# A graph network's decoder product in three fp32r products, and a new order of work where the last feed-forward layer begins

### What does this kernel compute?

```python
def _L0_gnn_ref(x, edge_index, edge_weight, wenc, benc, wdec, bdec, conv_weight, lin_weight):
    h = jax.nn.sigmoid(x @ wenc.T + benc)
    h2 = h @ conv_weight
    msgs = h2[src] * edge_weight[:, None]
    agg = jax.ops.segment_sum(msgs, dst, num_segments=x.shape[0])
    hout = agg + h @ lin_weight.T
    return hout @ wdec.T + bdec            # the decoder: 1250x500 @ 500x1024

def _L0_ffn_ref(lhs, rhs):                 # rows and columns scaled to int8, integer product
    acc = jax.lax.dot_general(q_lhs, q_rhs, ...)
    return acc.astype(jnp.float32) * lhs_scale * rhs_scale

def _L1_gnn_ref(emotions_feat, W1, b1, Wg, bg, row, col):
    x1 = emotions_feat @ W1 + b1
    for k in range(4):                     # tanh attention over the edges, gnn = gnn + agg
        ...
    return jnp.concatenate([x1, gnn], axis=1)

def _L1_ffn_ref(x, W_r, W_k, W_v, mu_r, mu_k):
    x_prev = jnp.concatenate([jnp.zeros((B, 1, C), x.dtype), x[:, :-1, :]], axis=1)
    xr = mu_r * x + (1.0 - mu_r) * x_prev
    xk = mu_k * x + (1.0 - mu_k) * x_prev
    r = jax.nn.sigmoid(xr @ W_r)
    return r * (jnp.square(jax.nn.relu(xk @ W_k)) @ W_v)
```

### What was edited?

The decoder multiplies high and low parts, as the attention and the feed-forward layer do: ScalarE rounds `houtT` and `wdec` to fp32r, VectorE takes the differences, and TensorE does three products of 512 columns in place of one in float32. The groups of the linear product and of the product with the edge matrix become 500, 500 and 250 columns (they were 418, 416, 416), so that each group holds whole tiles. The decoder waits for the groups that its tile reads, and for its PSUM banks. Three tiles of x are staged ahead of the decoder instead of five; the int8 matrices change places in SBUF.

At the begin of the feed-forward layer GpSimd adds the states of tiles 5 to 7 between its last splits of the attention matrices, and those of tiles 8 and 9 after the splits of weight blocks 2 and 3. The rounding of weight block 2 moves ahead of ScalarE's copies, the new states of tiles 8 and 9 move behind VectorE's mixes, the turning goes ahead of source 7, and the second mix's rounding of block 0 goes behind the first gates.

```diff
+TILES = [(0, 4), (4, 4), (8, 2)]
+NODES = [(t0 * TN, cnt * TN) for t0, cnt in TILES]
-STATE_AT = {16: 0, 17: 1, 18: 2, 19: 3, 25: 4}
-THIRD_AT = 5
+STATE_AT = {16: 0, 17: 1, 18: 2, 19: 3, 25: 4, 26: 5, 27: 6, 28: 7}
+TURN_AT = 7
-STAGED = 5
+STAGED = 3
...
@@ gpsimd, the end of the last step
+            pool.wait_ge(ln_out, 3 * NT + HT)
+            for i in (2, 3):
+                low_weights(i, i % 2, weights(0, i))
             for t in range(len(STATE_AT), NT):
                 add_state(t)
-
-            for i in (2, 3):
-                low_weights(i, i % 2, weights(0, i))
@@ vector
+            def low_hout(a):
+                m, i = divmod(a, 3)
+                t0, cnt = TILES[i]
+                dve.wait_ge(hout_hi_set, a + 1)
+                nodes = slice(t0 * TN, (t0 + cnt) * TN)
+                dve.tensor_tensor(hout_lo[0:TN, m, nodes].rearrange("p (t n) -> p t n", n=TN),
+                                  houtT[:, m, nodes].rearrange("p (t n) -> p t n", n=TN),
+                                  hout_hi[0:TN, t0:t0 + cnt, m, :].bitcast(F32), ALU.subtract).then_inc(hout_lo_set, 1)
+
+            def low_wdec(k):
+                dve.wait_ge(wdec_hi_set, k + 1)
+                dve.tensor_tensor(wdec_lo[0:TN, k, :], wdec[:, k, :], wdec_hi[k][0:TN, :].bitcast(F32),
+                                  ALU.subtract).then_inc(wdec_lo_set, 1)
...
             dve.reciprocal(inv_row, rs_row).then_inc(rscale, 1)
+            for a in range(7):
+                low_hout(a)
             for a in range(7, 3 * MB):
                 hout(a)
+                if a - 7 < MB:
+                    low_wdec(a - 7)
+                low_hout(a)
...
                 mix(m)
                 if m:
                     low_mix(m - 1)
-                if m == 1:
-                    new_state(STEPS - 1, 2)
             low_mix(KD - 1)
+            new_state(STEPS - 1, 2)
@@ scalar
+            def high_hout(a):
+                m, i = divmod(a, 3)
+                t0, cnt = TILES[i]
+                act.wait_ge(hout_set, a + 1)
+                act.activation(hout_hi[0:TN, t0:t0 + cnt, m, :],
+                               houtT[:, m, t0 * TN:(t0 + cnt) * TN].rearrange("p (t n) -> p t n", n=TN),
+                               ACT.Copy).then_inc(hout_hi_set, 1)
+
+            def high_wdec(k):
+                if k == 0:
+                    act.wait_ge(ld_dec, LANDED)
+                    act.wait_ge(counts_set, NT + 1)
+                    act.wait_ge(rmax, KD)
+                act.activation(wdec_hi[k][0:TN, :], wdec[:, k, :], ACT.Copy).then_inc(wdec_hi_set, 1)
+
+            for a in range(7):
+                high_hout(a)
+            for k in range(MB):
+                high_wdec(k)
+            for a in range(7, 3 * MB):
+                high_hout(a)
...
                 elif i == 2:
-                    act.wait_ge(slot_free, NM)
+                    act.wait_ge(lo_set, NM)
...
+            high_weights(2)
             for c in range(HT):
                 half_copy(c)
...
                 mix_term(m)
                 if m:
                     high_mix(m - 1)
-                if m == THIRD_AT:
-                    high_weights(2)
...
                     mix_term((2 * half + 1) * KD + d)
-                    if d == 0:
-                        if half == 0:
-                            act.wait_ge(x3_ready, NT)
-                        else:
-                            act.wait_ge(block_mm, 2 * BLOCKS)
-                    high_mix((2 * half + 1) * KD + d)
-                    if half == 0 and d == 0:
+                    if d == 0 and half == 0:
                         high_weights(3)
+                    elif d == 0:
+                        act.wait_ge(block_mm, 2 * BLOCKS)
+                        high_mix((2 * half + 1) * KD)
+                    else:
+                        high_mix((2 * half + 1) * KD + d)
...
+                    if d == 0 and half == 0:
+                        act.wait_ge(x3_ready, NT)
+                        high_mix(KD)
@@ tensor, linear product and product with the edge matrix
-                        c0, cn = COLS[g]
+                        c0, cn = NODES[g]
...
-                c0, cn = COLS[i]
+                c0, cn = NODES[i]
@@ tensor, decoder
-            pe.wait_ge(ld_dec, LANDED)
-            pe.wait_ge(hout_set, 3 * MB)
+            pe.wait_ge(wdec_lo_set, MB)
             for t in range(NT):
+                for i, (first_tile, _) in enumerate(TILES):
+                    if t == first_tile:
+                        pe.wait_ge(hout_lo_set, 3 * (MB - 1) + i + 1)
                 for h in range(2):
                     if t >= 2:
                         pe.wait_ge(dec_out, 2 * (t - 2) + h + 1)
+                    else:
+                        pe.wait_ge(hout_set, 3 * MB - 3 + 2 * t + h)
+                    col = slice(h * HALF, (h + 1) * HALF)
                     for k in range(MB):
-                        last = pe.matmul(bank(2 * (t % 2) + h), houtT[:, k, t * TN:(t + 1) * TN],
-                                         wdec[:, k, h * HALF:(h + 1) * HALF], start=(k == 0), stop=(k == MB - 1))
+                        high, low = hout_hi[0:TN, t, k, :], hout_lo[0:TN, k, t * TN:(t + 1) * TN]
+                        w_high, w_low = wdec_hi[k][0:TN, col], wdec_lo[0:TN, k, col]
+                        for j, (lhs, rhs_k) in enumerate(((high, w_high), (high, w_low), (low, w_high))):
+                            last = pe.matmul(bank(2 * (t % 2) + h), lhs, rhs_k,
+                                             start=(k == 0 and j == 0), stop=(k == MB - 1 and j == 2))
                     last.then_inc(dec_mm, 1)
...
-                    if (k, g, s, d) == (STEPS - 1, 2, NT - LATE, 0):
+                    if (k, g, s, d) == (STEPS - 1, 2, TURN_AT, 0):
                         turn_first_half()
```

More of the change, by code:

```diff
@@ L164, in build @@
         h2 = tiles(o_a, NT, EMB)
-        qT = at(o_a, NT * KD * TN // 2, 128).bitcast(BF16).rearrange("p (t k n) -> p t k n", t=NT, k=KD)
+        qR = at(o_a, KD * D // 2, 128).bitcast(BF16).rearrange("p (k n) -> p k n", k=KD)
         counts16 = at(NT * PADN, NT * N // 2).bitcast(I16).rearrange("p (s n) -> p s n", n=N)
@@ L174, in build @@
         houtT = tiles(o_b, MB, N)
+        hout_lo = own("hout_lo", o_b, [128, MB, N])
         state = own("state", o_b, [128, NT, H], F32)[0:TN]
@@ L179, in build @@
         wdec = tiles(o_c, MB, D)
+        wdec_lo = own("wdec_lo", o_c, [128, MB, D])
         m_scratch = own("m_scratch", o_c, [128, RING, 4 * TN], F32)
@@ L186, in build @@
         hT = tiles(o_d, MB, N)
-        qR = at(o_d, KD * D // 2, 128).bitcast(BF16).rearrange("p (k n) -> p k n", k=KD)
+        hout_hi = own("hout_hi", o_d, [128, NT, MB, TN])
+        qT = at(o_d, NT * KD * TN // 2, 128).bitcast(BF16).rearrange("p (t k n) -> p t k n", t=NT, k=KD)
         o_e = aligned(o_d + NT * H)
@@ L196, in build @@
         b1_row = at(o_e, H)
+        o_wdec = [NT * PADN + NT * N // 2 + (STAGED + k) * D for k in range(MB - 1)] + [o_e + D]
+        wdec_hi = [own(f"wdec_hi{k}", o, [128, D]) for k, o in enumerate(o_wdec)]
+        assert o_wdec[MB - 2] + D <= o_a
         tmp = [at(o_e + D + b * H, H) for b in range(2)]
@@ L240, in build @@
         prod = [at(o_prod + b * HN, HN, 128) for b in range(2)]
-        o_third = aligned(o_c + 4 * HN)
+        o_third = o_c
         o_w = [aligned(o_prod + 2 * HN), aligned(o_f + 2 * D + 2 * HN - D), o_third + D]
@@ L261, in gate_bank, with gate_at @@
             return bank((4 if half == 0 and d < 2 else 0) + 2 * (d % 2) + g, n, 128)
+        def gate_at(d):
+            return (d + KD // 2) % KD
         def weights(half, d):
@@ L268, in build @@
         assert o_xop[1] + 2 * KD * HP <= SPLIT and aligned(o_mixt + 2 * HN) + D <= o_xl
-        assert o_third + 2 * D <= o_c + KD * HN <= o_mixt and o_xl + (KD + 1) * HP <= o_f
+        assert o_third + 2 * D <= o_c + KD // 2 * HN <= o_hi and o_c + KD * HN <= o_mixt and o_xl + (KD + 1) * HP <= o_f
         assert o_mixed + HP <= NT * PADN + NT * N // 2 + (NT - LATE) * H
@@ L347, in build @@
         mm, mm_out, hout_set = sem("mm"), sem("mm_out"), sem("hout_set")
+        hout_hi_set, hout_lo_set, wdec_hi_set, wdec_lo_set = (sem("hout_hi_set"), sem("hout_lo_set"),
+                                                              sem("wdec_hi_set"), sem("wdec_lo_set"))
         dec_mm, dec_out, xb_ready = sem("dec_mm"), sem("dec_out"), sem("xb_ready")
@@ L1040, in _ @@
                         dve.tensor_tensor(prod[n % 2][:, c0:c0 + cn], bank(2 * (d % 2) + g, cn, 128),
-                                          gates[:, d, c0:c0 + cn], ALU.mult).then_inc(prod_set, 1)
+                                          gates[:, gate_at(d), c0:c0 + cn], ALU.mult).then_inc(prod_set, 1)
                     if d:
@@ L1287, in _ @@
                     mix_term((2 * half + 1) * KD + d)
-                    if d == 0:
-                        if half == 0:
```

(15 more changed lines are left out.)

### Where does the old version spend its time?

One profiled execution on the slowest core, in us unless ns is written; L12 is line 12 of the kernel. 1 busy time (PEld: TensorE's weight loads), 2 busy tenths in 40 slices (PEclk: granted clock), 3 DMA queues, 4 the chain that ended last, 5 costly groups with the idle time before them and its releaser, 6 DMA issues.

```text
span 1180.1 us, 16793 instructions
## 1 busy us (share of the span) xinstructions
PE 1135.1 (96%) x5732; PEld 862.5 (73%) x5732; DVE 723.2 (61%) x1453; ACT 528.8 (45%) x1022; POOL 423.8 (36%) x394
## 2 busy tenths in 40 slices
PE   5899999999999899999999999998999999999997
PEld 3566556555444455567778788776999998999997
DVE  7788778866077867775585774857642346542222
ACT  8766667520057510263453454536643425543310
POOL 2133333471454011154344354464333332333331
PEclk9999999989999999999999999999999999999999
DMA  8100100243132200010000000010122221222235
GB/s 234 53 1 1 36 6 32 72 124 87 44 98 88 98 1 1 18 53 1 1 18 1 1 1 1 1 36 1 54 77 84 62 65 55 89 71 73 83 92 159
DMA packets 20516, 61.10 MB, mean 52 GB/s; under 512 B 2580, under 2 KB 6229, under 8 KB 20445
## 3 DMA queue, kind: packets, MB, share of 16 engines
q1 hardware_dynamic: 20445, 60.18, 17.0%
HBM read 55.06 MB, written 5.12 MB: 51 GB/s over the span
## 4 chain that ended last, share of the span: by engine, by line
PE 65%; issue 18%; POOL 8%; DVE 5%; ACT 2%; DMA 0%; POOLq 0%; DVEq 0%; SPq 0%; ACTq 0%
PE ps L1568 14%; PE ps L1619 14%; PE ps L1487 6%; PE ps L1464 6%; PE ps L1441 5%; PE ps L1375 5%; PE ps L1359 4%; POOL m_lo L537 3%; PE ps L1387 3%; PE ps L1394 3%; POOL w_lo L542 3%; POOL arena_high L503 2%; PE ps L1478 2%; PE ps L1361 1%; PE ps L1348 1%
## 5 line engine op out<-in xcount | busy, mean ns | idle before, releaser
L1619 PE MATMUL ps<-x_hi,w_hi 128*128 128x314 f32 (+1 forms) x736 | 227.5, 309 | 0.2
L1619 PE MATMUL ps<-x_hi,w_lo 128*128 128x314 f32 (+1 forms) x736 | 225.8, 307 | 0.0
L1619 PE MATMUL ps<-x_lo,w_hi 128*128 128x314 f32 (+1 forms) x736 | 225.4, 306 | 0.0
L542 POOL TENSOR_TENSOR w_lo<-w_raw,w_hi 128x1024 fp32r<-128x1024 f32 x48 | 115.5, 2407 | 228.8 <-ACT w_hi L1193 227.5
L537 POOL TENSOR_TENSOR m_lo<-m_scratch,m_hi 125x500 fp32r<-125x500 f32 (+1 forms) x120 | 132.4, 1113 | 158.7 <-ACT m_hi L1202 158.5
L1568 PE MATMUL ps<-g_hi,m_hi 125*125 125x512 f32 x400 | 162.1, 405 | 5.3 <-POOL m_lo L537 5.3
L1568 PE MATMUL ps<-g_lo,m_hi 125*125 125x512 f32 x400 | 160.3, 401 | 0.0
L1568 PE MATMUL ps<-g_hi,m_lo 125*125 125x512 f32 x400 | 159.3, 398 | 0.0
L1619 PEld LDWEIGHTS ps<-x_hi,w_hi 128*128 128x128 f32 x736 | 138.8, 189 | 0.6 <-POOL w_lo L542 0.6
L1619 PEld LDWEIGHTS ps<-x_lo,w_hi 128*128 128x128 f32 x736 | 139.0, 189 | 0.0
L1619 PEld LDWEIGHTS ps<-x_hi,w_lo 128*128 128x128 f32 x736 | 138.8, 189 | 0.0
(11 more groups left out here) (176 smaller groups left out, 1865.9 us busy)
## 6 DMA issues: line engine op xcount, KB each, us to landing
w_raw<-in_W_ffn SPq DMA_DIRECT2D x48, 512.0 KB, 3.5
arena_high<-in_x SPq DMA_DIRECT2D x10, 448.0 KB
arena_high<-in_rhs SPq DMA_DIRECT2D x8, 512.0 KB, 3.5
arena_low<-in_rhs SPq DMA_DIRECT2D x8, 512.0 KB, 3.8
arena_low<-in_x SPq DMA_DIRECT2D x1, 2240.0 KB
arena_low<-in_x SPq DMA_DIRECT2D x5, 448.0 KB
out_x<-arena_low SPq DMA_DIRECT2D x1, 2240.0 KB
arena_low<-in_W SPq DMA_DIRECT2D x1, 2048.0 KB, 8.5
```

The costliest lines, as they stand in the source:

```text
L542: pool.tensor_tensor(w_lo[b][:], w_raw[raw][:], w_hi[b][:].bitcast(F32), ALU.subtract).then_inc(w_lo_set, 1)
L1619: last = pe.matmul(bank(2 * b + g, cn, 128), lhs[w_at][:, w], rhs_s[operand][:, k, c0:c0 + cn], start=(k == 0 and j == 0), stop=(k == KD - ...
```

### What were the times without the change?

| what | before |
|---|---|
| median of three runs | 1182.12 us |
| the profiled execution's time | 1183.7 us |
| its span | 1180.1 us |
| TensorE busy | 1135.1 us (96%) |
| VectorE, ScalarE, GpSimd busy | 723.2, 528.8, 423.8 us |
| mean granted TensorE clock | 0.989 |
| TensorE busy, 341.5 to 410 us (decoder) | 63.82 of 68.5 us |
| VectorE and ScalarE busy there | 55.17 and 47.35 us |
| TensorE busy, 805 to 831 us (last sums, turning, first blocks) | 21.05 of 26 us |
| TensorE busy, 846 to 1000 us (feed-forward layer) | 152.48 of 154 us |
| edge chunks added by VectorE, 120 to 180 us (beside products of 500 columns) | 50 in 60 us |
| edge chunks added, 200 to 220 us (beside products of 416 or 418 columns) | 20 in 20 us |

### What did the forecast say?

The prediction took TensorE to bound the kernel nearly everywhere, with VectorE nearly the bound in the decoder. Its terms, 12 + 0.9 - 2 + 5 = 16 us saved, gave 1166 us, range 1160 to 1173.

### What happened to the run time?

The edit saved 0.93% of the run time.

The changed kernel took 1169.47 us, the median of five runs (1167.67 to 1174.24); the kernel before, timed beside it, 1181.34 us. The ratio is 0.9907, with a 95% interval from 0.9882 to 0.9931: by it 11 us faster, between 8.1 and 13.9 (the two medians lie 11.9 us apart). The profiled execution's span is 1167.2 us against 1180.1.

The account below looks back on a forecast made before the run.

Parts of the forecast that it names:

- Three fp32r products cost less than one in float32: Decoder: 24 fp32r products of 512 columns at 0.233 us cost 5.59 us a tile, 1.33 less, 13.3 over ten tiles.
- I expect a period of 6.1 us, and 12 us saved: Decoder: VectorE needs 6.02 us a tile, TensorE 5.59 and 0.44; 12 us saved where the int8 layer begins.
- The decoder starts sooner: Decoder's start: 0.9 us sooner, since it no longer waits for the last group's addition.
- The new column groups cost the edge stage 2 us: Linear product's 48 edge chunks: 32 grow to 1.2 us, 16 need some 0.9; 1 to 4 us lost, 2 likely.
- The feed-forward layer's begin gives 5 us and "TensorE is full behind it": Feed-forward layer's begin: first blocks 4.5 us sooner, earlier turning perhaps 0.5; TensorE full behind, so it reaches the end.
- The first two weight blocks: Feed-forward layer's begin: 18.3 us for 13.8 us of products; they should run nearly back to back, 4.5 us sooner.
- norms and turning: Feed-forward layer's begin: the earlier turning gives perhaps 0.5 us more, as ScalarE's copies now wait for GpSimd's last split.

### Why was the prediction right, and where its terms were off?

The forecast was 16 us faster, 1166 us in a range of 1160 to 1173; 1169.47 us and 11 us faster were measured (ratio 0.9907, 0.9882 to 0.9931), inside the range. Two terms were too good by 4 and by 3 us or more, and the range was wide enough for both. The main cause of the outcome is the decoder: with the decoder's part of the change alone the kernel took 1169.58 us, as much as with all of it (1169.47). With the part at the feed-forward layer's begin alone it took 1179.6 us, ratio 0.9994 (0.9984 to 1.0004), no gain that can be told from noise.

- **Three fp32r products cost less than one in float32: right.** The forecast took 0.233 us for each product of 512 columns from the attention, 5.59 us a tile. The trace has 24 of them in 5.62 us, where the float32 tile took 6.92 (16 instructions of 0.433 us).
- **"I expect a period of 6.1 us, and 12 us saved": the term that was mis-sized.** The decoder went from 72.6 to 64.5 us, 8.1 saved. The forecast saw that VectorE's tile is as long as TensorE's, but took VectorE's time from one tile of the kernel before (6.02 us), in which the norm took 0.96 us, and no time for longer meetings with GpSimd. In the kernel before seven norms of the decoder had met GpSimd and taken up to 2.01 us, and it cost nothing, for VectorE then waited that much less for TensorE: 0.28 us behind the norm of 2.01, 1.49 us behind one of 0.81. Without that slack they count. A norm of VectorE takes 0.81 us alone, and took 2.87 and 2.82 where a GpSimd instruction of 2.41 us had begun just before it: it ended 0.55 us behind GpSimd. With GpSimd's work beside the decoder cut to 8 columns all norms took 0.81 us and the decoder 60.3 us, 12.3 less than before, which is the forecast's number. So 4.2 us went to this contention, which the forecast named at the feed-forward layer but not in the decoder, where the same pair of engines meets. The Trainium skill, "SBUF — State Buffer", section "Who interferes with whom", states it as a rule: a VectorE instruction in a two-port mode, which a float32 `tensor_scalar` within SBUF can enter, and a GpSimd instruction hold a shared pair of ports for their whole length, and whichever starts first blocks the other. By that rule the trace agrees, in both directions: a GpSimd multiplication that began behind a norm took 2.93 us instead of 2.41. The same section of the Trainium skill says that a VectorE instruction with at most one input in SBUF, outside the two-port modes, does not contend with GpSimd; the trace agrees here too: VectorE's addition of PSUM and SBUF stayed at 0.69 us while a GpSimd instruction ran (354.82 to 357.23 us).
- **The decoder starts sooner: right.** Forecast 0.9 us; at the full clock the edge matrix product took 87.5 us with the old groups and 86.1 with the new, 1.4 less.
- **The new column groups cost the edge stage 2 us: right, and a little less.** From the first linear product to the end of the edge stage it was 53.0 us before and 54.2 after. The passes beside the chunks took TensorE 1.23 us with 500 columns, as forecast, and 0.81 with 250; with 416 columns it had been 1.09 and not the 1.0 that the forecast used, so TensorE alone would have lost nothing (32 passes 0.14 us longer, 16 passes 0.28 shorter). But VectorE needed 0.88 us for each of the 16 chunks beside 250 columns, close to the 0.9 of the forecast, and so TensorE waited 2.03 us for it at the begin of the product with the edge matrix, where it had waited 0.83:

```profile
228.58 3.77 PE L1441 MATMUL ps<-arena_low 125*125 125x418 f32 x10 [0.83 <-DVE flag L736]
```

```profile
228.96 31.34 PE L1499 MATMUL ps<-arena_low 125*125 125x500 f32 x80 [2.03 <-DVE flag L751]
```

- **The feed-forward layer's begin gives 5 us and "TensorE is full behind it": the step that failed.** The first two weight blocks went from 18.4 to 14.0 us, 4.4 of the 4.5 forecast; norms and turning gave 0.3 of 0.5. Then 2.7 us were given back, because TensorE was not full behind it any more. In the kernel before weight block 4 was ready a microsecond before TensorE asked for it. The change put the additions of the last two states behind GpSimd's split of weight block 3, and that split waits for ScalarE's rounding of block 3, which waits for TensorE to finish the first two blocks. ScalarE, whose steps follow one another in the order of the program, waits 2.91 us for those additions before the second mix, and rounds weight block 4 only three steps of its loop later; TensorE waited 2.48 us for its low part. The earlier demand of TensorE was not the cause: with the additions put ahead of that split the first two blocks took the same 14.0 us, block 4 was ready 0.5 us before TensorE came to it, the wait was gone, the rest of the layer took 342.5 us as before the change instead of 345.2, and the kernel took 1164.2 us, ratio 0.9862 (0.9846 to 0.9878). In two of three profiled kernels with that wait TensorE's granted clock fell to its lower level behind it (0.83 over ten us), and the rest took 346.6 us.

The terms as measured at equal clocks add up to 7.8 (decoder, 72.6 to 64.8) + 1.4 - 1.2 + 4.4 + 0.3 (norms and turning) - 2.7 to 4.1 = 8.6 to 10 us, against 11 measured with an interval of 8.1 to 13.9. The rest stays open, and it is more than noise where the intervals are narrower: with the last two additions put ahead the terms add up to 12.7 us, and the kernel was 16.3 us faster (14.4 to 18.2). That this is the forecast's 16 us is chance, for the decoder still took 64.8 us in it. The profiles show two places where the clock differed, and some of the rest may lie there. In the product with the edge matrix it fell in one of two profiles with the old groups and in one of four with the new. Before the edge stage (34 to 41 us of the span) it was 0.76 and 0.51 in the two with the old decoder, and 1.00 in three of the four with the new, 0.76 in the fourth; the first chunk of edges was added at 47.5 and 49.0 us in the former and at 45.8 to 47.4 in the latter. Whether that is the change's doing no run shows.

### What carries over to other kernels?

When the bounding engine of a loop gets faster, take the next engine's period from a tile in which nobody is in its way, and then list who else works beside it: time that was hidden in a wait (here GpSimd's company in VectorE's norms) comes out at full price. When a helper's work is moved behind another, ask what that other waits for, and follow the engine that prepares the next operand: it does its steps in order, and a wait put in front of an unrelated step (here 2.91 us for two additions) delays the operand too, which had been ready only 1 us before it was needed. Moving a helper's work off one busy place is only worth what its new place doesn't cost; here the order of two pieces of it decided between nothing and the whole gain.

### What did the runs show of the hardware?

- A float32 norm of 125x1024 on VectorE that began 0.09 us behind the start of a GpSimd `tensor_tensor` of 2.41 us took 2.87 us instead of 0.81: it did not run slowly beside it, its end hung on GpSimd's end. In the decoders of five profiled kernels 28 such norms began 0.05 to 2.1 us behind a GpSimd instruction's start; they took 0.89 to 2.91 us, and every one ended 0.55 or 0.56 us behind GpSimd's end. Additions with one input in PSUM were not touched (0.69 us).
- Idle time of 2.5 us in front of the same matmul, after the same work, left the granted clock at 1.00 in one profiled kernel and put it at 0.50 (1.2 GHz) for 3.4 us in another. The same wait thus cost 2.7 or 4.1 us. The edge matrix product, too, took 86.1 or 89.4 us with the same instructions, behind the same 20 one-column products and the same 2.03 us of idle time at its begin; and with the decoder's part alone the rest of the feed-forward layer took 344.0 us, with a clock of 0.58 over 3 us between its halves, where two other kernels took 342.5.
